# Fifteen norms of a decoder kernel without the eight identity products behind their last transposes

**Trace summary.** The page is one execution under the profiler, slowest core; times in us unless marked ns, Lnnn a source line. Parts: engine busy times, 40 slices in busy tenths (PEclk is TensorE's granted clock), DMA queues, the critical chain, the costliest instruction groups (busy, mean ns, idle before and its releaser), DMA issues. The chain is left out here.

```text
span 3035.4 us, 74105 instructions
## 1 busy us (share of the span) xinstructions
PE 2572.2 (85%) x25429; PEld 2086.9 (69%) x25429; DVE 1720.1 (57%) x4320; ACT 1276.6 (42%) x3972; POOL 1035.9 (34%) x1328
## 2 busy tenths in 40 slices
PE   4999797477999999999674789999994996997796
PEld 3777686166777777777564667776884885776685
DVE  2565486854666666666546646655343983554434
ACT  2443343444444444444333445542452653442253
POOL 2000543234332323232324334434543552011654
PEclk8999897588999999999777999989996997997798
DMA  2000000002000000000200000012331000001332
GB/s 51 2 0 1 13 1 8 1 26 87 1 0 0 0 0 0 0 0 0 58 1 5 22 1 1 1 48 69 103 89 27 1 0 4 1 0 43 104 113 84
DMA packets 108176, 73.21 MB, mean 24 GB/s; under 512 B 19087, under 2 KB 101232, under 8 KB 107731
## 3 DMA queue, kind: packets, MB, share of 16 engines
q1 hardware_dynamic: 99795, 53.96, 6.3%
q0 software_dynamic: 8192, 16.79, 1.8%
HBM read 42.15 MB, written 28.57 MB: 23 GB/s over the span
## 5 line engine op out<-in xcount | busy, mean ns | idle before, releaser
L1520 POOL TENSOR_TENSOR l_xattn_probs<-l_xattn_probs,l_xattn_rsum 128x820 f32<-128x820 f32 x128 | 198.9, 1554 | 509.5 <-DVE l_xattn_rsum L1727 509.5
L1682 ACT ACTIVATE l_xattn_probs<-l_xattn_scores,l_xattn_neg_max 128x205 f32<-128x205 f32 x512 | 214.5, 431 | 169.5 <-DVE l_xattn_neg_max L1720 169.5
L1735 DVE COPY l_xattn_probs_t<-l_xattn_pt 103x512 f32<-103x512 f32 x256 | 175.4, 685 | 64.4 <-PE l_xattn_pt L1606 64.4
L2712 DVE TENSOR_TENSOR l_ffn_hidden<-l_ffn_silu,l_ffn_up 128x256 f32<-128x256 f32 x184 | 77.5, 421 | 184.7 <-ACT l_ffn_silu L2540 178.3
L1606 PE MATMUL l_xattn_pt<-ident,l_xattn_probs 128*103 128x128 f32 x1024 | 167.0, 286 | 4.5 <-DVE l_xattn_probs_t L1735 2.9
L1606 PEld LDWEIGHTS l_xattn_pt<-ident,l_xattn_probs 128*103 128x103 f32 x1024 | 127.0, 168 | 43.7 <-issue 43.4
L2540 ACT ACTIVATE l_ffn_silu<-l_ffn_gate 128x256 f32<-128x256 f32 x184 | 70.7, 384 | 196.1 <-PE l_ffn_up L2451 196.1
L2352 POOL DMA_INDIRECT mix_in<-l_ffn_tokens,l_ffn_row_of x128 | 123.5, 965 | 85.6 <-DVE l_ffn_row_of L2619 48.1
L1720 DVE TENSOR_REDUCE l_xattn_neg_max<-l_xattn_scores 128x4 f32<-128x820 f32 x128 | 129.2, 1009 | 38.4 <-PE l_xattn_scores L1592 38.1
L1623 PEld LDWEIGHTS l_xattn_o<-l_xattn_probs_t,l_xattn_v 103*64 103x64 f32 x2048 | 109.2, 136 | 60.3 <-issue 55.9
L1623 PE MATMUL l_xattn_o<-l_xattn_probs_t,l_xattn_v 103*64 103x128 f32 x2048 | 140.1, 279 | 0.7 <-DVE l_xattn_heads_out_t L1743 0.7
(11 more groups left out here) (748 smaller groups left out, 7192.5 us busy)
## 6 DMA issues: line engine op xcount, KB each, us to landing
mix_out<-l_ffn_sorted SPq DMA_DIRECT2D x20, 512.0 KB, 4.2
l_ffn_sorted<-mix_in SPq DMA_DIRECT2D x12, 512.0 KB, 4.7
mix_in<-zeros SPq DMA_DIRECT2D x10, 512.0 KB, 4.9
l_ffn_sorted<-mix_in SPq DMA_DIRECT2D x8, 448.0 KB, 6.3
mix_in<-l_ffn_tokens,l_ffn_row_of POOLq DMA_INDIRECT x128, 2.2
l_ffn_sorted<-mix_in SPq DMA_DIRECT2D x8, 256.0 KB, 3.0
mix_out<-l_ffn_sorted SPq DMA_DIRECT2D x8, 192.0 KB, 2.0
out<-x_tokens SPq DMA_DIRECT2D x2, 640.0 KB, 4.4
```

The source lines that it names most:

```text
L1520: nc.gpsimd.tensor_tensor(P[:, u, :, 0:NK], P[:, u, :, 0:NK], rsum[:, u, :].unsqueeze(2).to_broadcast([128, 4, NK]), ALU.mult) \
L1682: last = nc.scalar.activation(P[:, u, hh, 0:NK], S_ps[:, u % 2, eo, jj * NK:(jj + 1) * NK], ACT.Exp, bias=nmax[:, u % 2, eo, jj:jj + 1], a ...
L1735: nc.vector.tensor_copy(PT[:, u % 2, pair, :], PT_ps[0:KH, :]).then_inc(turned_copied.sem, 1)
```

**Timings so far.**

| reading | value |
|---|---|
| median time | 3039.45 us |
| profiled execution: its time, its span | 3037.16 us, 3035.4 us |
| PE, busy | 2572.2 us (85%) |
| PE weight loads, busy | 2086.9 us (69%) |
| DVE, busy | 1720.1 us (57%) |
| ACT, busy | 1276.6 us (42%) |
| POOL, busy | 1035.9 us (34%) |
| mean granted clock of TensorE | 0.918 of full speed |

**Reference program.**

```python
def _layernorm(x, axis=-1, eps=1e-05):
    m = jnp.mean(x, axis=axis, keepdims=True)
    v = jnp.var(x, axis=axis, keepdims=True)
    return (x - m) / jnp.sqrt(v + eps)
```

**Change tried.** The last statement of TensorE's part of `normalize` is left out. The 12 products at the start of a norm and the four between two groups of transposes stay, and so do the products that some stages make at their own start.

```diff
                 if logits is not None:
                     for i in range(NQ - 3, NQ):
                         evacuated[i % 2].wait(pe, i // 2, 1)
                         logits.rows(i)
-                keep_clock(nc, c, spare, 8)
```

**Outcome.** Faster: a run takes 0.78% less time than it did.

Without the eight products the kernel takes 3016.36 us (median of 4 executions, 3015.32 to 3019.25), against 3040.61 us before in the same comparison: a ratio of 0.9922, with a 95% interval of 0.991 to 0.9934, or 24.25 us less. The profiled execution has a span of 3013.7 us.

The account below looks back on a forecast made before the run. At a norm's end no throughput binds: all engines meet and the last to arrive sets when the next block begins. 3039.45 - 24 (products removed) + 6 (half-clock starts) gave about 3022 us, range 3009 to 3038 us.

Parts of the forecast that it names:

- The norms without logits give about 14 us.: At the end of twelve norms without logits, removing the products saves about 1.1 us each, some 14 us in all.
- The norms with logits give some 10 us.: In three norms with logits all products are exposed: 3.76 us and an estimated 3 us twice, some 10 us.
- The barrier would follow the copy as closely as it followed TensorE.: At a norm's end the barrier follows the copy as it followed TensorE, 0.77 us; the 24 us at most assumes it.
- Longer idle times would make three to five more stages begin at half clock, at 1.6 us each, and 6 us would come back.: Behind the barriers, TensorE's longer idling causes three to five more half-clock starts, about 1.6 us each, giving back 6 us.
- The way to a slower kernel: Low clock follows nearly every norm into the stage: 39 us less 24 us, about 3055 us; chance of slower 0.12.

**Why the prediction held, and the term that was off.**

The main cause of the measured outcome: the eight products stood behind the last useful work of each norm, ahead of a barrier that all engines wait for, so what outlasted that work was paid in full. Call the time from a norm's last useful work (its last copy, or its last logits product) to the first work of the next block its tail. The fifteen tails shrank by 24.49 us in sum, and the kernel by 24.25 us (21.9 us when measured once more). When the products were left out but VectorE held the end of each norm up for about as long, the kernel took 3046.45 us against 3041.95 us before: none of the gain was left, with TensorE relieved all the same.

*The norms without logits give about 14 us.* Right. Twelve tails shrank by 14.03 us. In n2a it is 1.80 to 0.76 us, the 1.06 us by which TensorE's products outlasted VectorE's copy, less 0.02. The twelve are less alike than the 1.1 us each that were forecast: n2c, whose products ran at half clock in part, gave 2.40 us.

*The norms with logits give some 10 us.* Right: 3.56, 3.59 and 3.31 us, where 3.76 and twice 3 us were forecast. There the products began where the useful work ended, at half clock for most of the time, so they cost nearly twice their full-clock time of about 2 us. A kernel that kept them there alone took 3026.13 us against 3020.06 without any; its three tails were long again by 10.7 us, while its median rose by 6.1 us.

*The barrier would follow the copy as closely as it followed TensorE.* Right: TensorE works again 0.79 us behind the copy after, against 0.77 us behind its own end before.

*Longer idle times would make three to five more stages begin at half clock, at 1.6 us each, and 6 us would come back.* This is the term that was off. The idle time did grow as foreseen, in n2a from 0.77 to 1.52 us. What came back is 24.49 us less the measured gain: 0.2 us by the first measurement, whose interval allows for anything from nothing to 4.4 us, and 2.6 us by the second, whose interval reaches to 7.8 us. That so little came back is why the kernel took 3016 and not 3022 us. The medians and the first interval put it below 6 us; the second interval doesn't exclude 6 us.

Neither the number of starts nor their price was as forecast. Eleven norms are followed by a stage that has TensorE work at its start. Of these eleven starts, 6 had a granted clock of 0.56 or less over their first 3 us before, 6 after, and 7 when the changed kernel was profiled again; the mean was 0.675 before and 0.674 after. One start fell to half clock (n2c, 0.75 to 0.50) and one rose to full clock: behind n0c TensorE idled 2.60 us after the change and 2.06 before, and the 40 passes that follow took 4.70 us after and 6.33 before. Three more boundaries lead from one norm to the next. There the clock did fall, from 1.00 each to 0.73, 0.52 and 0.97, and to 0.72, 0.57 and 0.51 when profiled again. But two of these following norms took as long as before within 0.05 us, and the third 4.83 and 5.79 us against 4.81. So a start at half clock cost from nothing to 1.6 us by what stood behind it, and all of them were priced like the dearest.

Nor does the length of the idle time settle the clock. The Trainium skill, in "TensorE: Matmul & The Clock Gate", section "What's actually happening", has the half rate as the default that activity lifts, judged in a window that runs on its own and isn't started by the kernel. By that, the same gap can end at either clock, and the trace agrees: behind n2x TensorE idled 2.34 us in both profiles of the changed kernel, and the next 3 us had a granted clock of 0.97 in one and 0.51 in the other. Behind n0c it looks like more than chance: in all three profiles in which TensorE idled 2.60 us there, 40 passes took 4.70 us, and after 2.06 and 2.11 us they took 6.33 and 6.16 us. Why is open.

*The way to a slower kernel*, the low clock behind nearly every norm, did not come with idle times of 1.5 us. It came where VectorE held the ends of the norms up and TensorE idled about 2.5 us and more: none of the eleven starts had full clock, their mean was 0.527, and the granted clock of the whole profiled execution was 0.909, against 0.918 before and 0.920 after. Even there the time was 4.5 us above before, not the 15 us that were reckoned.

That the products were of no use for the clock at all is not shown. With three of them per norm (two for the context), hidden under the last copy in all norms but one and none in the norms with logits, the three norms that follow a norm began at full clock again, but the kernel took 3021.41 us against 3020.06 without any, so nothing was won that these ranges show.

**What to carry to other kernels.**

Work that keeps TensorE's clock is free only while something useful ends later; behind the last copy ahead of a barrier each microsecond of it is a microsecond of the kernel. Read the cost as the end of the filler less the end of the last useful work, norm by norm, and compare it with what half clock would cost behind the barrier, over several boundaries and not one: in these runs a low clock cost nothing where the next block didn't wait for TensorE. If the barrier can't come earlier for another reason, the filler may still pay: with the ends held up by VectorE, the kernel without it lost some 6 us outside the tails, of which 4.9 us is an estimate for the clock.

**What the runs showed that was not expected.**

A longer idle gap can end at a higher clock. At one boundary, 2.06 us of idling ended at half clock (40 passes in 6.33 us), and 2.60 us ended at full clock (40 passes in 4.70 us), the latter in three profiles out of three. At another, 2.34 us ended near full clock in one profile and at half clock in the next. The tails of the norms repeat to 0.02 us in sum between two profiles of the same kernel, while the rest of its span moved by 3.3 us, so a count of tails is a finer measure of what such a change removes than the median, though it doesn't see what comes back elsewhere.
